# A graph layer's tiles: transpose and dense product two batches earlier, ScalarE's side passes re-spaced

### What does this kernel compute?

```python
def sage_conv(x, src, dst, W_l, b_l, W_r):          # N_NODES = 6250, D = 256, 206250 edges
    summed = segment_sum(take(x, src, axis=0), dst, N_NODES)
    deg = segment_sum(ones, dst, N_NODES)
    return summed / maximum(deg, 1)[:, None] @ W_l + b_l + x @ W_r

n = layernorm(x)
h = relu(sage_conv(n, src, dst, W1_l, b1, W1_r))     # layer 1
x = x + sage_conv(h, src, dst, W2_l, b2, W2_r)       # layer 2
t = layernorm(x)                                     # then a mixture of 8 experts, top 2
w = dense(softmax(top_k(t @ Wg + bg, 2)))
for e in range(8):
    y += w[:, e:e+1] * (gelu(t @ E1[e] + eb1[e]) @ E2[e] + eb2[e])
return x + y
```

### What does the change do?

Behind batch j of a tile's 16 (numbered from 0), `turn` and `t_copy` move from 6 to 4, and `dense` from 9 to 7. The weight passes of ScalarE move: scale from 1 and 8 to 1 and 10, high from 4 and 11 to 7 and 13, squares from 9 and 13 to 8 and 12. The mean (M_AT) and the relu (H_AT) stay where they are in VectorE's order.

```diff
-T_AT, D_AT, M_AT, H_AT = 6, 9, 3, 12
+T_AT, D_AT, M_AT, H_AT = 4, 7, 3, 12
 ...
-SCALE_AT, HIGH_AT = (1, 8), (4, 11)
-SQUARE_AT = (9, 13)
+SCALE_AT, HIGH_AT = (1, 10), (7, 13)
+SQUARE_AT = (8, 12)
```

### What did one profiled run look like?

The page is one execution under the profiler, slowest core; times in us unless marked ns, Lnnn a source line. Parts: engine busy times, 40 slices in busy tenths (PEclk is TensorE's granted clock), DMA queues, the critical chain, the costliest instruction groups (busy, mean ns, idle before and its releaser), DMA issues. The chain is left out here.

```text
span 2242.8 us, 64228 instructions
## 1 busy us (share of the span) xinstructions
PE 2054.2 (92%) x21169; PEld 1806.9 (81%) x21170; DVE 1482.8 (66%) x4192; ACT 1110.8 (50%) x2040; POOL 574.6 (26%) x475
## 2 busy tenths in 40 slices
PE   0179999999999999999999999999599999999996
PEld 0068888878888888888888888888389888888986
DVE  4886777787887777344444444444477777777775
ACT  5756666677776555233333333333244444444442
POOL 3610000045544000022233322223122222233222
PEclk9999999999999999999999999999699999999998
DMA  8336767478887544364554544554523333323332
GB/s 191 118 136 225 260 236 259 170 270 301 289 304 264 189 175 164 114 229 155 162 167 155 155 156 152 159 168 133 223 42 49 47 47 51 48 47 49 49 48 34
DMA packets 178545, 346.90 MB, mean 155 GB/s; under 512 B 39277, under 2 KB 150253, under 8 KB 165189
## 3 DMA queue, kind: packets, MB, share of 16 engines
q1 hardware_dynamic: 135637, 262.20, 35.5%
q0 software_dynamic: 35088, 67.25, 13.1%
q10 hardware_dynamic: 7776, 16.91, 2.0%
HBM read 164.28 MB, written 182.03 MB: 154 GB/s over the span
## 5 line engine op out<-in xcount | busy, mean ns | idle before, releaser
L1046 PE MATMUL bank<-arena 128*128 128x256 f16 x4802 | 1104.9, 273 | 0.0
L1044 PE MATMUL bank<-arena 128*128 128x257 f16 (+1 forms) x4802 | 1104.6, 273 | 0.0
L1044 PEld LDWEIGHTS bank<-arena 128*128 128x128 f16 x4802 | 468.7, 98 | 45.9
L1046 PEld LDWEIGHTS bank<-arena 128*128 128x128 f16 x4802 | 466.9, 97 | 45.7
L879 ACT ACTIVATE arena<-bank 128x392 f16<-128x392 f32 x784 | 376.9, 498 | 252.0 <-PE bank L1034 247.9
L1002 ACT ACTIVATE work<-bank,eb1T,cc 128x256 f32<-128x256 f32 x448 | 252.5, 564 | 330.4 <-PE bank L1260 329.8
L1260 PE MATMUL bank<-work,arena 128*128 128x256 f16 x2688 | 368.7, 274 | 2.7 <-ACT work L994 2.7
L1276 PE MATMUL bank<-arena,work 128*128 x2688 | 366.8, 273 | 0.0
L1034 PE MATMUL bank<-onehots 128*128 128x98 f16 x3136 | 272.1, 209 | 31.5 <-DVE onehots L1463 28.4
L754 POOL DMA_INDIRECT out_nodes<-work,ml x112 | 174.3, 1556 | 461.5 <-DVE work L1756 433.4
L1463 DVE TENSOR_TENSOR onehots<-iota,keyt 128x1024 f16<-128x1024 f16 x392 | 285.6, 728 | 6.4
(11 more groups left out here) (198 smaller groups left out, 1931.3 us busy)
## 6 DMA issues: line engine op xcount, KB each, us to landing
adj_d<-arena SPq DMA_DIRECT2D x47, 1568.0 KB, 5.5
arena<-adj_d SPq DMA_DIRECT2D x47, 1568.0 KB, 6.5
xs_d<-work SPq DMA_DIRECT2D x42, 1280.0 KB, 11.0
arena<-in_L_ffn_W SPq DMA_DIRECT2D x32, 512.0 KB, 4.6
work<-in_L_ffn_W POOLq DMA_DIRECT2D x32, 512.0 KB, 7.0
split_d<-work POOLq DMA_DIRECT2D x32, 512.0 KB, 6.9
work<-xs_d SPq DMA_DIRECT2D x56, 256.0 KB, 2.7
arena<-split_d ACTq DMA_DIRECT2D x5, 2048.0 KB, 12.9
```

The lines of the kernel that those rows point to most:

```text
L1044: pe.matmul(into[:, 0:width], block, table[:, a, 0:width], start=(a == 0), stop=False, skip_group_check=True)
L1046: last = pe.matmul(into[:, 0:D], block, table[:, a, LO[layer]:LO[layer] + D], start=False, stop=(a == NT - 1), skip_group_check=True)
```

### What were the times without the change?

| what | us |
|---|---|
| median of 3 runs | 2242.61 (2241.05 to 2243.57) |
| the profiled execution | 2244.27, span 2242.8 |
| TensorE busy over the span | 2054.2 (92%) |
| TensorE busy in 150 to 600 us | 436.86 of 450 |
| TensorE busy in 600 to 750 us | 143.96 of 150 |
| VectorE / ScalarE busy in 600 to 750 us | 117.16 / 102.63 of 150 |

### What was predicted before the run?

The prediction took TensorE to bound layer 1, with only its idle time to win: 2242.6 us, less 17.2 of waits for one-hots, plus 2.6 left over, gave 2228.0 us. The range was 2223 to 2239 us.

### Faster or slower?

New time over old: 0.9917, so faster.

The kernel took 2224.31 us (2222.59 to 2224.34) beside 2242.75 us for the kernel before: 18.4 us less, a ratio of 0.9917 with a 95% interval of 0.99 to 0.9934. The profiled execution had a span of 2221.1 us, at a granted clock of 0.989 over the span as against 0.988.

What follows compares the result with a forecast made beforehand.

Steps and rivals of the forecast that it cites:

- That TensorE bounds layer 1 and only its idle time can be won: Layer 1, about 125 to 905 us: TensorE busy nearly throughout, its work unchanged, so only its idle time can be won.
- That the waits come from GpSimd's pass stretching VectorE's one-hots: 450 to 750 us: one-hots started during GpSimd's pass took 2.40 us against 0.68; 18 waits, 17.2 us together.
- The one wait that the prediction followed: A wait after VectorE's relu at 694.37: one-hots took 2.40 us, and TensorE reached the next tile 0.74 us too early.
- That 1.7 us of lead cover a stretch of 1.72 us: Dense product two batches of 0.85 us earlier: 1.7 us of lead cover the 1.72 us stretch and the longest wait, 1.3 us.
- That 2 to 3 us of waits for one-hots would remain in the high tiles: High passes at batches 7 and 13 make GpSimd's passes overlap other one-hots; 2 to 3 us of waits left for that.
- the size allowed for: The 2 to 3 us of waits left for GpSimd's passes overlapping other one-hots, entered in the sum as 2.6 us.
- That the other stretches of layer 1 had next to nothing to win: Layer 1 outside 450 to 750 us: TensorE's waits for one-hots were put at next to none.
- That ScalarE's copies would have the same time as before: Turn and dense stay three batches apart, so ScalarE's copies between them have the same time as before.
- The way to the other side: GpSimd's pass over mean and fifth-batch one-hots, late last eviction: 16 tiles wait 1.5 us, not 1.1; about 2249 us; slower 0.05.
- The prediction's sum: Whole kernel: 2242.6 us less 17.2 us of waits for one-hots plus 2.6 us of remaining waits gives 2228.0 us.

### Why was the prediction right, and where its steps missed?

The main cause of the gain is the earlier dense product. It gives VectorE a lead in the one-hot ring that absorbs GpSimd's hold on VectorE, that is, the time for which a VectorE instruction beside GpSimd's pass on the expert weights gets longer. With transposes and dense product two batches earlier and only the first high pass moved out of the copies' way, the kernel took 2225.05 us, where the kernel before took 2242.85 beside it; the full change took 2224.31. In that kernel a one-hot still took 2.62 us, in place of 0.68, beside a GpSimd pass in 14 of the 16 high tiles (those with ScalarE's high passes), and TensorE's waits for one-hots in 450 to 750 us fell from 17.2 us to 0.4.

- **That TensorE bounds layer 1 and only its idle time can be won: right.** Its idle time in 150 to 750 us fell from 19.18 to 2.86 us, and the kernel became 18.4 us shorter.
- **That the waits come from GpSimd's pass stretching VectorE's one-hots: right, shown.** With GpSimd's pass cut to 32 of 1024 columns and nothing moved, the kernel took 2222.18 us and TensorE did not wait in 450 to 750 us at all. The one wait that the prediction followed stood for most tiles only. In five of them, every other one from 478 to 614 us, it was the copy of the keys ahead of a tile's one-hots that was held, 2.2 us in place of 0.28, with a wait of 1.3 us behind it, as in these rows of the kernel before (VectorE, then TensorE). Both kinds have the same cause and the same cure.

```profile
478.45 2.22 DVE L1454 COPY keyt<-keys 128x256 f16 x1
...
482.11 0.35 PE L1034 MATMUL bank<-onehots 128*128 128x98 f16 x4 [1.30 <-DVE onehots L1463]
```

- **That 1.7 us of lead cover a stretch of 1.72 us: right, shown** by the 2.62 us one-hot that no longer reached TensorE. In tiles without a GpSimd pass VectorE came to the tile's end about 1.75 us before TensorE, where it hardly waited before. Without the lead, the passes at their new places alone took 2241.06 us, with 14.1 us of waits for one-hots left.
- **That 2 to 3 us of waits for one-hots would remain in the high tiles: missed.** None remained there. In 14 of the 16 tiles the first GpSimd pass came to lie on the relu, whose second step grew from 0.29 to 1.37 us with time to spare, and the second lay on a wait of VectorE and on the mean, which it did not slow. In the first two tiles the passes still stretched one-hots, to as much as 2.73 us, and the lead absorbed it. There is one wait of 2.6 us left, but it is for an eviction: where the high passes begin, one of them waited 4.1 us for a weight store. That it has the size allowed for is luck.
- **That the other stretches of layer 1 had next to nothing to win: missed by about 3 us.** The list of TensorE's waits showed about 1 us in 150 to 450 us, its busy time had 1.98 us missing there, and the tiles of that stretch became 3.1 us shorter in all. Two things add up to this. The squares, moved from behind batches 9 and 13 to 8 and 12, let the last eviction of a tile end sooner: the weight loads' waits for evictions fell from 6.1 to 3.9 us in 150 to 440 us, and 17 tiles became 2.2 us shorter. With the passes moved alone they became 2.1 us shorter, and with transposes and dense product moved alone 0.1. Most of the other 0.9 us is one wait for one-hots, of 0.7 us, in a tile without a GpSimd pass: there VectorE computes the scales of the experts between the relu and the next one-hots. It stayed when the passes were moved alone and went when transposes and dense product were moved alone. Its row in the kernel before:

```profile
446.07 0.35 PE L1034 MATMUL bank<-onehots 128*128 128x98 f16 x4 [0.71 <-DVE onehots L1463]
```

- **That ScalarE's copies would have the same time as before: right for the full change, but it passed over what makes it so.** With transposes and dense product moved alone, the copies and the first high pass both stood behind batch 4, TensorE waited 16.5 us for evictions, and the kernel took 2239.78 us. The re-spacing of the passes alone took 2241.06 us, 1.8 us less than the kernel before and not clear of the noise, yet without moving the first high pass most of the gain is lost.
- **The way to the other side, a GpSimd pass over the mean and the next one-hots together with a late last eviction, cost next to nothing.** The pass does lie over the mean, and ended at 588.56 where the one-hots began at 588.65. Even a later end had room: these one-hots were ready at 589.81, and the count that uses them started at 590.52. The last eviction cost little more: weight loads waited for evictions 5.0 us in 19 times in 450 to 750 us, none over 0.3 us, and 4.0 us in 19 times where only the first high pass was moved beside transposes and dense product.

The prediction's sum was a gain of 14.6 us, and the change brought 18.4. Where the rest lies can be read from the start of the transposes (TensorE, L1055), which comes once in a tile. These are the starts at the first tile shown, 17 tiles later, 2 tiles later and 17 tiles later, for the kernel before and then for the kernel after:

```profile
151.87 0.33 PE L1055 MATMUL bank<-ident,meanhl 128*128 128x128 f16 x3
...
419.95 0.22 PE L1055 MATMUL bank<-ident,meanhl 128*128 128x128 f16 x1
...
452.09 0.28 PE L1055 MATMUL bank<-ident,meanhl 128*128 128x128 f16 x2
...
738.51 0.28 PE L1055 MATMUL bank<-ident,meanhl 128*128 128x128 f16 x2
```

```profile
148.68 0.33 PE L1055 MATMUL bank<-ident,meanhl 128*128 128x128 f16 x3
...
414.51 0.28 PE L1055 MATMUL bank<-ident,meanhl 128*128 128x128 f16 x2
...
445.77 0.33 PE L1055 MATMUL bank<-ident,meanhl 128*128 128x128 f16 x3
...
716.86 0.33 PE L1055 MATMUL bank<-ident,meanhl 128*128 128x128 f16 x3
```

The tiles with squares became 2.2 us shorter (268.08 to 265.83), the two behind them 0.9 (32.14 to 31.26), and the stretch with the high tiles 15.3 (286.42 to 271.09), together 18.5 us. So about 3.1 us of the 3.8 that the sum lacked lie outside the high tiles, and 0.7 in them.

### What carries over to other kernels?

Where a helper engine stalls a producer for a fixed time, it can be cheaper to give the producer that much lead, by handing it its own input earlier, than to look for a place where the two do not meet: here 1.7 us of lead took away 17 us of waits with the collisions still there. Look first for a long wait of the producer inside its order of work, as VectorE's wait for the dense product was, since that is where its lead is lost. And when work is moved forward on one engine, see what it now stands beside on the next: the same two-batch move brought 3.1 us or 17.8 us, depending on one pass of ScalarE.

### What did the runs show of the hardware?

GpSimd's pass and some of VectorE's instructions ran one after the other, not at half speed each. In the kernel before, where GpSimd got in first, a fp16 copy of 0.28 us took 2.2 us and a fp16 one-hot of 0.68 us took 2.40. In the first pass of each high tile but the first one, in the kernel before, it was GpSimd's pass that grew, as in this stretch, from VectorE's and from GpSimd's timeline:

```profile
706.91 0.69 DVE L1463 TENSOR_TENSOR onehots<-iota,keyt 128x1024 f16<-128x1024 f16 x1
707.51 0.56 DVE L1463 TENSOR_TENSOR onehots<-iotak,keyt 128x784 f16<-128x784 f16 x1
710.95 0.48 DVE L1489 SCALAR_TENSOR_TENSOR tmp<-bank,cc,biasb 128x256 f32<-128x256 f32 x1 [2.88 <-PE bank L1073]
...
705.83 4.23 POOL L674 TENSOR_TENSOR work<-work 128x1024 f16<-128x1024 f32 x1 [5.78 <-ACT work L910]
```

The pass ends at 710.06, 2.0 us after the last one-hot (708.07), about the 2.1 us that it takes undisturbed: it seems to have stood outside through four one-hots in a row. The other 14 such passes also ended 2.0 us after the last one-hot of such a row. This is not so wherever VectorE works without a gap. With ScalarE's passes moved alone, a pass came in behind one one-hot and held the next (VectorE's timeline, then GpSimd's):

```profile
493.95 0.68 DVE L1463 TENSOR_TENSOR onehots<-iota,keyt 128x1024 f16<-128x1024 f16 x1
494.56 2.50 DVE L1463 TENSOR_TENSOR onehots<-iotak,keyt 128x784 f16<-128x784 f16 x1
...
493.95 2.68 POOL L674 TENSOR_TENSOR work<-work 128x1024 f16<-128x1024 f32 x1 [1.38 <-ACT work L910]
```

What decides between the two was not tried by a run. The mean's two steps, which read PSUM, kept their 0.48 us beside a pass. The Trainium skill, SBUF — State Buffer, section "SBUF: two separate sides", says that VectorE and GpSimd share one pair of ports, that whoever comes first holds it for the whole instruction, and that only some VectorE instructions ask for it. This case's traces agree with the hold (2.40 us for 0.68) and with its being selective. Where GpSimd was kept out, one-hots that began after the recorded start of its pass went ahead of it, which differs from the rule that the first holds the ports; but this is a reading of spans on GpSimd, which are rough.
